# Identity products on TensorE ahead of four waits in a conv and attention pipeline

### What does this kernel compute?

```python
x = x + deform_conv2d(_gn(x), ...)            # group norm, 3x3 deformable convolution
x = x + conv_attention(_gn(x), ...)           # softmax attention over 1024 pixels, 16-wide q and k
t = _to_tokens(x)
t = t + attention2(_ln_t(t), ...)             # softmax attention with a distance bias, width 128
t = t + moe(_ln_t(t), ...)                    # top 2 of 8 experts, 128 -> 256 -> 128, gelu
t = t + linear_attention(_ln_t(t), ...)       # 16 heads: out = q (k^T v) / HW, k and v normalized
t = t + moe(_ln_t(t), ...)
x = _from_tokens(t, x)
```

### What does the change do?

Four waits get products of the identity with itself ahead of them, 128 x 128 in 32 bits, written into the bank that the next real product uses: 16 before the first and 2 before the second group sum, 12 before the first and none before the second half of the normalized tokens, 10 before the first energies, 8 before the state product. For that the claim of the bank moves ahead of the wait.

```diff
+RUN_ON = dict(group=(16, 2), tokens=(12, 0), energies=10, state=8)
...
+            def run_on(bank, n):
+
+                for _ in range(n):
+                    pe.matmul(psum[bank][:, 0:P], ident, ident, start=True, stop=True)
+
             def group(m, w, name, bank, c):
 
+                claim(bank)
+                if name == "gn1":
+                    run_on(bank, RUN_ON["group"][c])
                 pe.wait_ge(sem(name + "_stat"), at(m, 2, c + 1))
-                claim(bank)
                 pe.matmul(psum[bank][:, 0:1], grp, stat[w]["gst"][:, c:c + 1], start=True, stop=True)\
...
                 elif step in (6, 15):
                     h = step // 9
+                    claim("0")
+                    run_on("0", RUN_ON["tokens"][h])
                     pe.wait_ge(sem("ln2_tn"), at(m, 2, h + 1))
-                    half_T("0", tnF, h, "ln2_T")
+                    for j in range(4):
+                        last = pe.transpose(psum["0"][:, j * P:(j + 1) * P], tnF[:, 4 * h + j, :], ident)
+                    last.then_inc(sem("ln2_T"), 1)
...
                 if a == 0:
+                    claim("0")
+                    run_on("0", RUN_ON["energies"])
                     pe.wait_ge(sem("qk1_kept"), at(m, 2, 2))
                     pe.wait_ge(sem("v1_kept"), at(m, 1, 1))
...
                     if j < NT:
-                        claim(str(j % 2))
+                        if a or j:
+                            claim(str(j % 2))
...
                 elif step == 24:
                     kvs = kv.rearrange("p (a b) -> p a b", a=NT)
-                    pe.wait_ge(sem("layer3_kept"), at(m, 10, 6))
                     bank = SHARED["state3", 0]
                     claim(bank)
+                    run_on(bank, RUN_ON["state"])
+                    pe.wait_ge(sem("layer3_kept"), at(m, 10, 6))
```

### What does the profiler show before the change?

How to read it: one execution, slowest core, us unless ns; L and a number is a source line. 1 busy time by engine, 2 the same in 40 slices (tenths; PEclk the granted TensorE clock), 3 DMA queues, 4 the chain that set the end, 5 groups by cost and what they waited for, 6 DMA issues and landing times.

```text
span 2674.4 us, 35713 instructions
## 1 busy us (share of the span) xinstructions
PE 1910.2 (71%) x10720; PEld 1516.7 (57%) x10720; DVE 1487.7 (56%) x3415; ACT 1021.2 (38%) x1800; POOL 611.0 (23%) x599
## 2 busy tenths in 40 slices
PE   3777778877788767777787777877788778554523
PEld 1555665656566656656566565666666666444422
DVE  2356555765478645675477645675377634731521
ACT  2034164425362536315363345425373444221211
POOL 0000202032204122332203222332204122433222
PEclk7989988978999889888898889988999888776757
DMA  6901941573448444673448444673448444154333
GB/s 234 190 1 45 221 142 53 136 186 104 126 143 195 131 128 135 138 189 106 126 135 184 138 135 127 154 183 115 120 146 188 136 135 117 33 152 143 89 96 110
DMA packets 278313, 358.64 MB, mean 134 GB/s; under 512 B 31328, under 2 KB 205376, under 8 KB 277824
## 3 DMA queue, kind: packets, MB, share of 16 engines
q1 hardware_dynamic: 260000, 314.63, 44.2%
q0 software_dynamic: 16384, 33.59, 4.5%
q10 hardware_dynamic: 1696, 7.66, 0.7%
HBM read 283.57 MB, written 72.19 MB: 133 GB/s over the span
## 4 chain that ended last, share of the span: by engine, by line
PE 31%; DVE 22%; ACT 9%; another core or an unknown queue 9%; issue 9%; DVEq 7%; DMA 5%; SPq 3%; ACTq 3%; POOL 2%; PEld 1%; PEldq 0%; POOLq 0%
PE pair L933 7%; PE pair L981 3%; PE pair L814 3%; PE pair L801 3%; PE pair L993 2%; ACT L1251 2%; ACT hidden_sb L1251 2%; PE pair L775 2%; DVE nmax L1554 2%; DVE dist L1445 2%; PE pair L747 1%; DVE dist L1547 1%; PE pair L761 1%; PE pair L727 1%
## 5 line engine op out<-in xcount | busy, mean ns | idle before, releaser
L814 PE MATMUL pair<-dist,thirds 128*128 128x256 f32 (+6 forms) x1440 | 310.1, 367 | 86.4 <-DVE dist L1445 71.7
L1251 ACT ACTIVATE hidden_sb<-pair,wring 128x128 f32<-128x128 f32 x736 | 211.2, 368 | 377.2 <-PE pair L981 250.2
L814 PEld LDWEIGHTS pair<-dist,thirds 128*128 128x128 f32 x1440 | 264.6, 210 | 141.3 <-DVE dist L1445 78.2
L981 PE MATMUL pair<-turned_sb,wring 128*128 128x128 f32 x1472 | 238.1, 307 | 132.6 <-DVEq L1599 61.9
L981 PEld LDWEIGHTS pair<-turned_sb,wring 128*128 128x128 f32 x1472 | 206.5, 212 | 183.5 <-DVEq L1599 86.4
L933 PE MATMUL pair<-vt,dist 128*128 128x128 f32 x2048 | 280.6, 295 | 36.7 <-DVEq L1548 33.9
L933 PEld LDWEIGHTS pair<-vt,dist 128*128 128x128 f32 x2048 | 266.6, 209 | 55.2 <-DVEq L1548 42.9
L676 POOL DMA_INDIRECT gotten<-ys,row x256 | 248.5, 971 | 210.2 <-DMA ys<-by 136.1
L993 PE MATMUL pair<-wring,hidden_sb 128*128 128x128 f32 x1472 | 216.0, 295 | 61.7 <-DVE tnF L1567 18.4
L993 PEld LDWEIGHTS pair<-wring,hidden_sb 128*128 128x128 f32 x1472 | 198.9, 208 | 77.8 <-issue 51.9
L1445 DVE TENSOR_TENSOR dist<-dist,prob 128x1024 f32<-128x1024 f32 x144 | 173.5, 1224 | 111.3 <-DMA dist<-hats 57.1
(11 more groups left out here) (210 smaller groups left out, 2994.6 us busy)
## 6 DMA issues: line engine op xcount, KB each, us to landing
dist<-hats SPq DMA_DIRECT2D x576, 128.0 KB
wring<-wa SPq DMA_DIRECT2D x184, 321.0 KB
wring<-wb SPq DMA_DIRECT2D x184, 321.0 KB
prob<-hats SPq DMA_DIRECT2D x288, 128.0 KB
hats<-dist SPq DMA_DIRECT2D x40, 512.0 KB, 3.9
ys<-by SPq DMA_DIRECT2D x80, 256.0 KB
blocks_sb<-xs SPq DMA_DIRECT2D x32, 512.0 KB, 6.5
blocks_sb<-xs SPq DMA_DIRECT2D x16, 448.0 KB, 8.3
```

The source lines that it names most:

```text
L814: last = pe.matmul(pair[0][:, a:b], z[k // 3 % 2][:, c, k % 3, :], rhs(a, b), start=bank not in opened, stop=final, skip_group_check=True)
L981: last = pe.matmul(psum[bank][:, to:to + P], wring[:, r, h * P:(h + 1) * P], bT[b0 // 4 % 2][:, (b % 4) * P:(b % 4 + 1) * P], start=True, ...
L1251: last = act.activation(hid[b % 4][:, h * P:(h + 1) * P], psum[bank][:, of:of + P], ACT.Gelu, bias=wring[:, b % RINGW, B1_AT + h:B1_AT + h ...
```

### How fast was the old version?

| | |
|---|---|
| median of 3 runs | 2654.47 us (2652.16 to 2658.02) |
| profiled execution, its own time | 2676.15 us |
| its span | 2674.4 us |
| TensorE busy | 1910.2 us, 71% |
| VectorE busy | 1487.7 us, 56% |
| ScalarE busy | 1021.2 us, 38% |
| granted TensorE clock, mean | 0.854 |
| TensorE waits, group sums (L720 after L1366) | 33.8 us, 8 times |
| TensorE waits, first energies (L941 after L1483) | 31.2 us, 8 times |
| TensorE waits, state of layer 3 (L1067 after L1769) | 42.3 us, 8 times |
| TensorE waits, turned tokens (all L761 after L1508) | 77.7 us, 32 times |

### What happened to the run time?

New time over old: 1.0055, so slower.

| | before | after |
|---|---|---|
| median, 20 runs each | 2663.57 us (2645.07 to 2683.24) | 2676.69 us (2664.82 to 2700.74) |
| ratio to before | | 1.0055, 95% interval 1.003 to 1.0079 |
| profiled execution, its own time | 2676.15 us | 2683.14 us |
| its span | 2674.4 us | 2681.3 us |
| granted TensorE clock, mean | 0.854 | 0.884 |

The kernel became slower by 0.55%, about 13 us, although the granted clock rose. The forecast had started from the 2654.47 us of the first three runs of the kernel before. Single executions of either kernel spread over 35 to 40 us, so the traces are compared by the lengths of their stretches, and the times by their medians and ratios.

What follows compares the result with a forecast made beforehand. A chain TensorE, VectorE, TensorE with little slack was taken to bound the kernel around the changed waits, TensorE's clock being winnable. -2.2 - 2.0 - 0.5 + 2.1 = -2.6 us an image, times 8 about -21 us: 2633 us, range 2612 to 2660.

Steps and rivals of the forecast that it cites:

- a gain of 2.0 us an image: First energies: ten identity products, 2.2 us, fit the 3.9 us TensorE idles and keep its clock up; 2.0 us an image won.
- What the clock does behind the energies: After the wait for the first energies: if the clock stays up, L981's 3.75 us becomes about 1.9.
- The group sums: Wait for the group sums: sixteen products, 3.6 us, fit 4.2 us of idling; 2.2 us an image won, though the clock may fall.
- The tokens: First half of the tokens: twelve products, 2.7 us, against 0.52 us of idling; 2.1 us an image of delay, nothing won.
- The state: State product, beside VectorE's sampling work, which sets the pace: 0.5 us an image won.
- The forecast's own way to the other side: Clock falls behind group sums, VectorE takes half the energies' gain, fill overruns 0.5 us: 2667 us; slower by over 0.2%, 0.18.

### Why was the prediction wrong?

The kernel was forecast 0.8% faster, at 2633 us against the 2654.47 us of three runs, and took 2676.69 us against 2663.57 over 20 runs each, a ratio of 1.0055 (1.003 to 1.0079).

**The main cause: the ten identity products ahead of the first energies run behind their wait.** This is the step that failed: the forecast took the products to overlap the wait. It priced them rightly at the full clock (0.22 us each) and held them against the 3.9 us for which TensorE idled there, without asking when their bank comes free. Pair 0, the stretch of PSUM that they and the first energies go into, is released by VectorE's copy of v, the last step of that same wait. In the fifth image of the changed kernel TensorE idles 3.85 us, then spends 3.7 us on the products at a granted clock of 0.58 (3.6 us in the mean of the eight images), and only then forms the energies. With these products left out, the distance from the group sum to the energies fell by 28.2 us over the eight images, the next stretch, back at the lower clock, grew by 13.7 us, and the ratio to the kernel before went from 1.0055 to 1.0006. With the tokens' products left out in both, the kernel took 2668.78 us without the energies' products and 2680.82 us with them, 12 us more. With the same ten products in pair 1, which is free earlier, they took 2.50 us inside the wait and the ratio was 0.9988, 0.67% below the changed kernel. The forecast had a gain of 2.0 us an image here; in the traces it was a loss of 14.5 / 8 = 1.8 us.

**What the clock does behind the energies was read rightly.** In the fifth image it stayed at 1.00 for 8.2 us where it had been 0.59 (0.79 to 1.00 over the eight images, 0.50 to 0.68 before), and eight of the experts' products fell from 3.75 to 2.05 us together (1.9 forecast). The Trainium skill, in TensorE: Matmul & The Clock Gate, Part 1, says of this clock that "the default state is throttled, and activity releases the throttle". The trace agrees: in the fifth image the late products start at the lower level after 3.85 us of idling, and the clock is 1.00 in the window behind them.

**The group sums were oversized: 2.2 us an image, of which about a quarter arrived.** The forecast held sixteen products of 3.6 us against a mean wait of 4.2 us, but in three of the eight images of the kernel before, the fifth among them, the wait was 3.4 us. The products took 3.83 us and delayed the group sums by 4.5 us over eight images: the sum followed VectorE's last step by 5.0 us in all in place of 0.5. The clock in the 10.4 us behind was 0.84 in place of 0.54 (fifth image); it did fall again while q and k were projected, which took 5.38 us there and not 3.6 (about 3.7 in two of the images, 5.1 or more in the others). With these products alone the energies came 12.5 us sooner after the group sums over eight images than with none, or 9.1 us sooner after VectorE's last step ahead of them, 4.4 us were given back in the next stretch, and the ratio was 0.9994 against 1.0014: 0.20%, 5 us of the 17.6 forecast, and within the uncertainty of no gain. Where the rest went was not found.

**The tokens were seen rightly and priced too high: 2.1 us an image.** The tokens did come 1.9 us later (10.60 us after the residual product, not 8.70). But in the fifth image the experts' weight loads, the gathers and what resumes behind them start about 10.4, 28 and 51.5 us after the residual product with and without these products. Leaving them out moved the ratio by 0.25% in one pair of runs and by 0.08% in the other, 7 and 2 us in place of 17, neither clear of the noise.

**The state: 0.5 us an image forecast, too small to be seen.** With the group sums' products alone the ratio was 0.9994, and with the state's eight beside them 0.9998; an interval is 0.2% wide to either side, and the forecast gain is 4 us, 0.15%.

**The forecast's own way to the other side got the sign and one term, and not the main reason.** It had the clock fall behind the group sums, half of the energies' gain taken up by VectorE, and products that overrun their wait by 0.5 us an image, for 2667 us. The overrun was there at the group sums, 4.5 / 8 = 0.6 us. But the energies' gain was not taken up by VectorE: the clock behind them was high, and it was bought with products that stood in the way.

The Trainium skill, in PSUM — Partial Sum Buffer, Summary: rules for kernel authors, advises for reads that go on while TensorE runs to "target a different bank". The kernel's claims guard this by pair, and the traces show what the other pair is worth: in pair 0 the products waited 30.7 us in eight waits for VectorE's read to end, in pair 1 they followed TensorE's own work at once or within 0.2 us. What a product into a bank that is still being read would do, no run here shows.

What stays open is how these stretches add up to the time. From VectorE's last step ahead of the group sum to the residual product the changed kernel takes 641.4 us over eight images and the kernel before 636.1, 5.3 us more, and its tokens' stretch is another 13.5 us longer, for 13 us of the medians. With the energies' products in pair 1 the first of these is 618.2 us, 17.9 less than before, and the kernel is 0.12% faster, 3 us, which is no gain beyond the interval. So time lost here arrived at least in part, and time won hardly did. A single trace per kernel, with executions that spread over 35 to 40 us, does not place the rest.

### What carries over to other kernels?

A wait can be filled only with work whose own resources are free before the wait ends; look for the instruction that releases the bank of the filler, and if it is the one that ends the wait, choose another bank. A fill must also end close to the end of its wait: products that ran over their wait delayed the group sums by 0.6 us an image, and with the products in pair 1 a gap of 1.7 us left ahead of the real work was followed by the lower clock in both images that had it, one of 1.5 us by the full clock in five of six. A shorter stretch need not make the kernel shorter, as the 17.9 us won with the products in pair 1 and the 3 us that came of them show, so measure one fill at a time.

### What was not expected of the hardware?

While GpSimd issues its sixteen gathers, 1.25 us apart, ScalarE and VectorE stand for long times although what they read seems ready. In the fifth image of the changed kernel ScalarE's next work came 15.19 us after its last, with a releaser that the profile calls remote, 3.7 us after the last gather's start (1326.78 to 1330.51). The product that it reads, and the one behind that, had ended by 1321.9:

```profile
1318.60 1.60 PE L996 MATMUL pair<-turned_sb,wring 128*128 128x128 f32 x8 [3.34 <-issue]
1319.99 1.91 PE L1008 MATMUL pair<-wring,hidden_sb 128*128 128x128 f32 x8
...
1330.60 0.42 DVE L1627 TENSOR_TENSOR by<-pair,wring 128x256 f32<-128x256 f32 x1 [6.44 <-remote]
```

VectorE resumed at the same time. Without the tokens' products ScalarE resumed 3.8 us after the last gather's start (1315.24 to 1319.07). In the changed kernel this recurs in the six bursts of sixteen gathers between 720 and 2233 us: both engines resumed 3.7 to 3.9 us after the start of the last gather, after standing idle for 3.6 to 15.2 us; the bursts at the start and the end of the kernel do not show it so. Such a pause could take up time that TensorE has won before it; that, and its cause, was not tried.
